# A tower kernel's preparation in another order: one load queue, expert factors on ScalarE, projection weights before the last output chunks

## The chip, the cores and the metric

The kernel runs on one core of a Trainium2 chip. The metric is the device time of one execution in microseconds (us). A core has five engines that run side by side and meet at semaphores: TensorE (PE, matrix products), VectorE (DVE), ScalarE (ACT), GpSimd (POOL) and SyncE (SP, which here only issues transfers). Each runs its own instructions strictly in order, so a wait holds up everything behind it on its engine.

## What is computed

The reference makes 64 tokens of 1024 numbers for each of 32 images from a state-space kernel, puts a class token before them, and runs one attention layer and one linear layer with 16 low-rank experts over it. Cut to what matters:

```python
h = 2 * real(einsum('chn,hnl->chl', C * (A - 1) / log(A), exp(log(A) * t)))   # t = 0..1023
h = concatenate([cls_tok, h], axis=1)                                          # 32 x 65 x 1024
n = layernorm(h)
q, k, v = n @ Wq + bq, n @ Wk + bk, n @ Wv + bv
h = h + softmax_over_heads(q k / sqrt(32)) @ v                                 # attention per token
n = layernorm(h)
h = h + n @ W.T + bias + sum_e coeffs[e] * scales[e] * (n @ A[e].T) @ Bf[e].T
```

## The kernel before, in words

The work falls into a preparation and a pipelined loop. The loop takes 16 groups of 4 tokens (128 rows of token and image); functions take the group's number `n`, and group 0 is the class token. Per group, TensorE makes the tokens (`h_transposed`, L842), turns them (`h_by_token`, L851), projects them to queries, keys and values (`queries_keys_hi`, `queries_keys_lo`, values; L824), computes attention (`scores`, `attention`) and the output layer (`output_first`, `second_half`; L824). Every product is made of a high and a low part of each operand in three passes, so each weight matrix must first be split.

The preparation does this, and folds the experts and the layer norm's mean subtraction into the weights. It treats 14 **units** of 1024 columns, listed in `UNITS`: eight chunks `("w", i)` of the output weight, four `("kv", i)` of the key and value weight, two `("q", i)` of the query weight. Each unit lives in one of four PSUM banks (`BANKS`: 0 is T, 1 is Q, 2 is HT, 3 is F) and goes through five steps:

- `seed(n)` on ScalarE (L687) copies the raw weight into the bank, once the unit that held the bank before has been split (`unit_lo`).
- `expert(n)` on TensorE (L959), for output chunks only, adds the product of the expert factors `lora_a` and `lora_b`: four products, eight instructions in the trace.
- `less_mean(n)` on TensorE (L969) subtracts the mean over input rows, held in `mrow`. `whole(n)` is `expert` and `less_mean`.
- `high(n)` on ScalarE (L695) writes the high part, `low(n)` on VectorE (L1271) the low part; `low` frees the bank.

Three means come before: `mean_high(i)` (ScalarE, L699) and `mean_low(i)` (VectorE, L1275) split what TensorE sums in bank F from `ksum` (output weight, summed by VectorE, L1285, product L997), `kv_sum` (summed by GpSimd, L395, product L1012) and `q_sum` (GpSimd, L395; product L1022). The query weight has four heads per key head; `sum_wq(k)` on VectorE (L1281) sums each of its eight slabs, which pass through a ring of six buffers, so that SP issues slabs 6 and 7 only after `sum_wq(0)` and `sum_wq(1)`.

In between, the preparation makes the tables of the state-space kernel: phases (`arg`) and magnitudes (`mag`) on VectorE, sine and exponential on ScalarE, `products` on VectorE (L1289, L1290), products with the constant maps `part` on TensorE (`to_parts`, L981: first the z and v parts, signalled by `mapped` 1, later the b and a parts, `mapped` 2), copies out of F on ScalarE, and `amplitudes` on GpSimd, which give `u1` and `u2`. From those come group 1's `term` (GpSimd, L499), `powers_first` and `powers_second` (VectorE L1112, L1136; GpSimd L506, L510, L511), whose results `h_transposed(1)` waits for.

The expert factors are scaled by `coeffs * scales` and shifted by their row mean before use: before, ScalarE sums one half of `lora_a`, VectorE the other (L1325), and VectorE scales both (L1332). SP issues all loads of `weights()` in order; ScalarE issues `cst`, `lora_a` and `lora_b` on its own queue (L702 to L704).

The order on every engine is written out by hand, in one `setup` and one `start` function per engine. TensorE's `setup` ends with `whole` of units 9 to 12; its `start` begins with `h_transposed(1)`, `h_by_token(1)` and `cls_projected()`, the first projection, each behind a count of `unit_lo`.

Of the kernel before, what the change touches and what calls it, by code (L numbers as in the profile page):

```python
# [12 lines left out]
P = 128  # L13
C, H, N, L = 32, 64, 64, 1024
K = L // P
# [21 lines left out]
UNITS = [("w", 0), ("w", 1), ("w", 2), ("w", 3), ("w", 4), ("w", 5), ("kv", 3), ("kv", 2), ("kv", 1), ("w", 6),  # L37
         ("kv", 0), ("q", 0), ("q", 1), ("w", 7)]
BANKS = [0, 1, 2, 0, 1, 2, 0, 1, 2, 3, 0, 2, 1, 3]
OPEN = 3  # L40
PROJECTED = 13
# [74 lines left out]
def tower(nc, x, cls, cls_row, wq, wkv, bq, bkv, wt, fbias, fa, fb, const, maps, out):  # L116
    ctx = ExitStack()
    with ctx:
# [182 lines left out]
        with nc.Block() as block:  # L301
            @block.sync
            def _(sp):
# [87 lines left out]
            def _(pool):  # L391
# [17 lines left out]
                def setup():  # L409
# [4 lines left out]
                    pool.wait_ge(args_ready, 1)  # L414
# [4 lines left out]


# [17 lines left out]
                    pool.wait_ge(wq_summed, 2)  # L438
                    tt0(q_sum[:, :], wsum[:, 0, 0:GD], wsum[:, 1, 0:GD], ALU.add)
                    for k in range(2, K - 1):  # L440
                        pool.wait_ge(wq_summed, k + 1)
                        tt0(q_sum[:, :], q_sum[:, :], wsum[:, k, 0:GD], ALU.add)
                    pool.wait_ge(wq_summed, K)
                    g.tensor_tensor(q_sum[:, :], q_sum[:, :], wsum[:, K - 1, 0:GD], ALU.add).then_inc(q_summed, 1)
# [101 lines left out]
                def start():  # L546
# [10 lines left out]
                    cls_queries()  # L557
                    term(3)
                    queries(1)
# [35 lines left out]
            def _(act):  # L595
# [105 lines left out]
                def setup():  # L701
                    act.dma_start(cst[:, :], const).then_inc(const_in, 16)  # L702
                    act.dma_start(lora_a[:, :, :], fa.rearrange("(q p) n -> p q n", p=P)).then_inc(a_in, 16)
                    act.dma_start(lora_b[:, :, :], fb.rearrange("(q p) n -> p q n", p=P)).then_inc(b_in, 16)  # L704
# [5 lines left out]
                    a_.activation(lora_a[:, 0, :], lora_a[:, 0, :], ACT.Copy, accum_out=gate[:, 4:5]).then_inc(lora_summed, 1)  # L710
# [8 lines left out]
                    high(0)  # L719
                    act.wait_ge(args_ready, 1)  # L720
                    a_.activation(arg[:, :, :], arg[:, :, :], ACT.Sin, scale=TWO_PI).then_inc(sines_done, 1)
                    high(1)
                    seed(3)
                    high(2)
                    act.wait_ge(mapped, 1)
                    a_.activation(z[:, :, :], F[:, 512:512 + 2 * H].rearrange("p (i n) -> p i n", i=2), ACT.Copy).then_inc(z_copied, 1)
                    a_.activation(vv[:, :, :, :], F[:, 0:512].rearrange("p (i h b) -> p i h b", i=2, h=HEAD), ACT.Copy).then_inc(v_copied, 1)
                    seed(4)
                    seed(5)
                    high(3)  # L730
                    mean_high(1)
                    high(4)
                    seed(6)
                    seed(7)
                    high(5)
                    high(6)
                    high(7)
# [3 lines left out]
                                  F[:, 512:1024].rearrange("p (i h a) -> p i h a", i=2, h=HEAD), ACT.Copy).then_inc(parts_copied, 1)  # L741
                    seed(8)
                    mean_high(2)
                    high(8)
                    seed(9)
                    seed(10)
                    seed(11)
                    seed(12)
                    high(9)
                    high(10)  # L750
                    high(11)
                    high(12)
# [15 lines left out]
                def start():  # L768
                    setup()
                    h_transposed(1, 1)  # L770
                    seed(13)
                    h_by_token(1, htok[1])
# [35 lines left out]
            def _(pe):  # L808
# [53 lines left out]
                def queries_keys_hi(n, w):  # L862
                    pe.wait_ge(s["hi_done"], n)
                    pe.wait_ge(s["qk_evac"], n)
                    run(queries_keys(group(w))[:2 * K])
# [12 lines left out]
                def scores(n):  # L878
# [3 lines left out]
                    pe.wait_ge(s["kb_ready"], n + 1)  # L882
                    for b in range(B):
# [99 lines left out]
                def setup():  # L983
# [10 lines left out]
                    expert(2)  # L994
# [3 lines left out]
                    m.then_inc(mean_done, 1)  # L998
                    for n in range(3):
# [14 lines left out]
                    whole(6)  # L1014
                    whole(7)
# [3 lines left out]
                    whole(8)  # L1019
# [3 lines left out]
                    for n in range(9, PROJECTED):  # L1023
                        whole(n)

                def start():
                    setup()
                    pe.wait_ge(unit_lo, 11)
                    h_transposed(1, scored=False)
                    pe.wait_ge(unit_lo, 12)  # L1030
# [11 lines left out]
                    pe.wait_ge(s["whole_done"], 2)  # L1042
                    scores(1)
                    pe.wait_ge(unit_lo, PROJECTED + 1)
                    cls_attention()
                    queries_keys_hi(2, 0)
# [62 lines left out]
            def _(dve):  # L1109
# [182 lines left out]
                def setup():  # L1292
# [31 lines left out]
                    dve.wait_ge(a_in, 16)  # L1324
                    v.tensor_reduce(gate[:, 5:6], lora_a[:, 1, :].unsqueeze(1), AX_X, ALU.add).then_inc(lora_summed, 1)  # L1325
# [4 lines left out]
                    dve.wait_ge(lora_shift, 1)  # L1330
                    for q in range(2):
                        v.tensor_scalar(lora_a[:, q, :], lora_a[:, q, :], gate[:, q:q + 1], gate[:, 4 + q:5 + q],  # L1332
                                        ALU.mult, ALU.add).then_inc(lora_scaled, 1)

                    t, a = turns[:, :, :], arg[:, :, :]
                    dve.wait_ge(wt_in[0], 16)
                    tt0(ksum[:, 0, :], stage[:, 0, :], stage[:, 1, :], ALU.add)
                    tt0(t, wide(t_hi, first), power(HEAD), ALU.mult)
                    link0(v.tensor_scalar(a, t, ROUND, ROUND, ALU.add, ALU.subtract))
# [3 lines left out]
                    tt0(t, t, a, ALU.subtract)  # L1343
# [154 lines left out]
```

## Time and profile before

| | us |
|---|---|
| median of 3 runs (550.2 to 552.54) | 550.25 |
| the profiled execution | 549.3 |
| its span, first to last instruction | 547.5 |
| TensorE busy in the span | 502.2 (92%) |
| VectorE busy | 406.8 (74%) |
| ScalarE busy | 217.9 (40%) |
| GpSimd busy | 242.4 (44%) |

All stretches and starts below count from the start of the span; 1.8 us of the profiled execution lie around it. The busy shares are averages over two stages with different limits: the preparation, up to about 90 us, and the loop. "Chain" means the chain of waits, followed back from the last instruction. The granted clock of TensorE is told as a share of its full speed of 2.4 GHz.

### The profile page before, as it was taken

The page shows a single profiled execution, that of the slowest core. Times are in us where ns is not written, and L with a number is a line of the kernel's source. Part 1 is how long each engine was busy: PE and PEld are TensorE (multiplying, and loading weights), DVE is VectorE, ACT ScalarE, POOL GpSimd, SP SyncE. Part 2 cuts the span into 40 slices and gives each one's busy share as a digit, 9 for nine tenths or more (in the row PEclk, how much of TensorE's full clock was granted, in tenths as well). Part 3 has the DMA queues.
Part 4 walks back from the last instruction along what each step waited for, and adds up shares of the span by engine and source line. Part 5 has one row for each costly group of instructions (what it writes and reads, how often), then busy time and mean ns, then how long its engine had stood idle before and what let it go on. Part 6 is the DMA issues. An engine that isn't in the chain of part 4 may idle for free.

```text
span 547.5 us, 11400 instructions
## 1 busy us (share of the span) xinstructions
PE 502.2 (92%) x4610; PEld 457.1 (83%) x4610; DVE 406.8 (74%) x516; ACT 217.9 (40%) x292; POOL 242.4 (44%) x203
## 2 busy tenths in 40 slices
PE   2566967988999999999999999999999999999996
PEld 1223426968999999999999999999999999999996
DVE  3969846449888878778888777778777778887663
ACT  1243555363525265435253643434342525352400
POOL 0007742431576664545857545544352616150322
PEclk9987878999999999999999999999999999999999
DMA  8952200111030212121112121212122120203011
GB/s 347 406 217 56 79 11 1 26 30 40 12 77 20 69 41 57 40 41 49 41 48 51 40 50 40 49 40 50 41 49 51 38 57 29 57 20 65 14 41 48
DMA packets 50013, 34.68 MB, mean 63 GB/s; under 512 B 35856, under 2 KB 44176, under 8 KB 49456
## 3 DMA queue, kind: packets, MB, share of 16 engines
q1 hardware_dynamic: 49280, 31.73, 21.1%
q10 hardware_dynamic: 688, 2.32, 1.1%
q8 instruction: 32, 0.52, 0.4%
q14 instruction: 13, 0.11, 0.1%
HBM read 21.30 MB, written 12.75 MB: 62 GB/s over the span
## 4 chain that ended last, share of the span: by engine, by line
PE 79%; DVE 13%; DMA 3%; ACT 3%; issue 1%; ACTq 0%; DVEq 0%
PE F L824 28%; PE Q L824 27%; PE T L842 6%; PE T L884 4%; DMA lora_b<-in_fb 3%; PE HT L851 2%; PE F L920 2%; PE Q L959 2%; PE F L959 2%; DVE pm L1136 1%; PE F L931 1%; PE T L959 1%; PE T L933 1%; DVE bn L1121 1%; DVE hl L1237 1%
## 5 line engine op out<-in xcount | busy, mean ns | idle before, releaser
L824 PE MATMUL F<-fh,hh 128*128 128x256 f32 x512 | 105.5, 287 | 0.0
L824 PE MATMUL F<-fl,hh 128*128 128x256 f32 x512 | 102.6, 282 | 0.0
L824 PE MATMUL Q<-wh,hh 128*128 128x256 f32 x384 | 88.9, 297 | 0.0
L824 PE MATMUL Q<-wl,hh 128*128 128x256 f32 x384 | 83.2, 282 | 0.0
L824 PEld LDWEIGHTS F<-fh,hh 128*128 128x128 f32 x512 | 78.6, 189 | 1.5
L824 PEld LDWEIGHTS F<-fl,hh 128*128 128x128 f32 x512 | 78.7, 188 | 0.0
L524 POOL TENSOR_TENSOR QA<-qkc,cst 128x1024 f32<-128x1024 f32 x16 | 33.8, 2110 | 94.7 <-DMA qkc<-qk_scratch 82.8
L824 PE MATMUL F<-fh,hl 128*128 128x256 f32 x512 | 68.6, 287 | 0.0
L670 ACT ACTIVATE hh<-hw 128x512 fp32r<-128x512 f32 x32 | 20.2, 632 | 117.9 <-DVE hw L1234 116.5
L824 PEld LDWEIGHTS F<-fh,hl 128*128 128x128 f32 x512 | 64.0, 188 | 0.7
L824 PEld LDWEIGHTS Q<-wh,hh 128*128 128x128 f32 x384 | 63.4, 189 | 1.1
L824 PEld LDWEIGHTS Q<-wl,hh 128*128 128x128 f32 x384 | 63.5, 189 | 0.4
L517 POOL TENSOR_TENSOR stat<-stat,half 128x1 f32<-128x1 f32 x17 | 19.2, 1128 | 91.7 <-DVE stat L1124 91.7
L634 ACT ACTIVATE VB<-vt,cst 128x256 f32<-128x256 f32 x64 | 48.6, 759 | 16.9 <-DVE vt L1168 14.2
L824 PE MATMUL Q<-wh,hl 128*128 128x256 f32 x384 | 51.2, 283 | 0.0
L622 ACT ACTIVATE KB<-qkc,cst 128x256 f32<-128x256 f32 x64 | 32.7, 510 | 39.7 <-DMA qkc<-qk_scratch 38.1
L824 PEld LDWEIGHTS Q<-wh,hl 128*128 128x128 f32 x384 | 47.9, 188 | 0.1
L1253 DVE SCALAR_TENSOR_TENSOR E<-F,stat,htok 128x512 f32<-128x512 f32 x32 | 36.6, 1143 | 15.3 <-PE F L824 13.5
L1121 DVE BATCH_NORM_STATS2 bn<-htok 128x6 f32<-128x512 f32 x64 | 44.5, 695 | 3.0 <-ACT htok L614 0.9
L537 POOL TENSOR_TENSOR htok<-htok,ffn_bias 128x1024 f32<-128x1024 f32 x16 | 38.2, 2389 | 1.3
L499 POOL TENSOR_TENSOR pt<-xc,u 128x1024 f32<-128x1024 f32 x16 | 30.6, 1912 | 13.1 <-DMA xc<-in_x 9.3
L842 PE MATMUL T<-pm,qm 128*128 128x256 f32 x128 | 32.0, 395 | 3.5 <-DVE wl L1271 2.2
(237 smaller groups left out, 881.1 us busy)
## 6 DMA issues: line engine op xcount, KB each, us to landing
out_rows<-E SPq DMA_DIRECT2D x64, 128.0 KB, 2.1
stage<-in_wt SPq DMA_DIRECT2D x4, 1024.0 KB, 10.6
ring<-in_wq SPq DMA_DIRECT2D x8, 512.0 KB, 12.6
qk_scratch<-qk SPq DMA_DIRECT2D x16, 256.0 KB, 3.0
qkc<-qk_scratch SPq DMA_DIRECT2D x16, 256.0 KB, 2.6
wsum<-in_wkv SPq DMA_DIRECT2D x1, 2048.0 KB, 21.4
xc<-in_x SPq DMA_DIRECT2D x32, 64.0 KB, 2.3
lora_a<-in_fa ACTq DMA_DIRECT2D x1, 1024.0 KB, 12.6
```

Of the source, the lines that this page charges most:

```text
L499: g.tensor_tensor(pt[:, :, :, :], xi.unsqueeze(2).to_broadcast([P, R, K, C]), u2[:, at(n), :].unsqueeze(3).to_broadcast([P, R, K, C]), ALU ...
L524: g.tensor_tensor(QA[:, :, :, :], qkc[:, 0, :, :].unsqueeze(2).to_broadcast([P, B, R, D]), mask_q.unsqueeze(1).unsqueeze(3).to_broadcast([ ...
L537: g.tensor_tensor(t, t, ffn_bias[:, :], ALU.add).then_inc(s["h2b_ready"], 1)
L622: m = a_.activation(KB[:, :, q, :], qkc[:, 1, :, :], ACT.Copy, scale=mask_k[:, q:q + 1])
L634: m = a_.activation(VB[:, :, r, 0:G], vt[:, :, :].rearrange("p g n -> p n g"), ACT.Copy, scale=mask_v[:, r:r + 1])
L670: a_.activation(hh[w][:, ks, :], hw[w][:, ks, :], ACT.Copy).then_inc(s["hi2_done"], 1)
L824: m = mm(dst[:, at:at + 256], take(t, k), a[:, k, cols.start + at:cols.start + at + 256], start=(n == 0 and at == 0), stop=(n == 3 * K - 1 ...
L842: m = mm(T[:, 256 * r:256 * r + 256], qm[:, r, :, :].rearrange("p a b -> p (a b)"), pm[:, r, :, :].rearrange("p k c -> p (k c)"), start=Tr ...
L884: m = mm(T[:, P * b:P * b + P], QA[:, b, :, :].rearrange("p r d -> p (r d)"), KB[:, b, :, :].rearrange("p s e -> p (s e)"), start=True, st ...
L959: mm(banks[BANKS[n]][:, 512 * o:512 * o + 512], lora_a[:, q, P * k:P * k + P], lora_b[:, q, 512 * o:512 * o + 512], start=False, stop=Fals ...
L1121: link(v.bn_stats(stats[:, 6 * i:6 * i + 6], t[:, 4 * i:4 * i + 4, :].rearrange("p k a -> p (k a)")))
L1253: signal(v.scalar_tensor_tensor(E[:, at].rearrange("p (a k) -> p a k", k=K), F[:, at].rearrange("p (a k) -> p a k", k=K), rs2, htok[w][:, ...
```

## The change

It touches only the order of things and which engine does a few of them.

- SP issues `cst`, `lora_a`, `lora_b` ahead of the output weight, on the one queue; ScalarE issues none.
- ScalarE sums both halves of `lora_a` and scales and shifts both (Identity with a scale and a bias per partition).
- VectorE does six small 64-element steps (L1360 to L1365) and the magnitudes' argument earlier, and `low(0)` to `low(2)` after `products`; ScalarE does `high(0)` after the sine of `arg`, and `seed(4)`, `seed(5)` before it waits for `mapped` 1.
- GpSimd's `kv_sum` waits for the end of `products` (`base_ready` 3, not `args_ready`), and `q_sum` comes before the amplitudes, not after.
- Units are reordered: the last key and value unit and both query units come ahead of output chunk 6, which with chunk 7 uses bank F; the first projection waits for 12 units, not 13.
- In `start`, half of group 2's projection passes come ahead of group 1's `scores`, `low(12)` and `high(12)` move there, and GpSimd's `queries(1)` comes ahead of `term(3)`.

```diff
-UNITS = [..., ("kv", 3), ("kv", 2), ("kv", 1), ("w", 6), ("kv", 0), ("q", 0), ("q", 1), ("w", 7)]
-BANKS = [0, 1, 2, 0, 1, 2, 0, 1, 2, 3, 0, 2, 1, 3]
+UNITS = [..., ("kv", 3), ("kv", 2), ("kv", 1), ("kv", 0), ("q", 0), ("q", 1), ("w", 6), ("w", 7)]
+BANKS = [0, 1, 2, 0, 1, 2, 0, 1, 2, 0, 2, 1, 3, 3]
-PROJECTED = 13
+PROJECTED = 12
@@ SP, weights(), ahead of the loads of wt; the same three are taken out of ScalarE's setup() @@
+                    sp.dma_start(cst[:, :], const).then_inc(const_in, 16)
+                    sp.dma_start(lora_a[:, :, :], fa.rearrange("(q p) n -> p q n", p=P)).then_inc(a_in, 16)
+                    sp.dma_start(lora_b[:, :, :], fb.rearrange("(q p) n -> p q n", p=P)).then_inc(b_in, 16)
@@ GpSimd, setup(); the steps of q_sum move here, to behind kv_sum @@
-                    pool.wait_ge(args_ready, 1)
+                    pool.wait_ge(base_ready, 3)
@@ ScalarE, setup() @@
-                    a_.activation(lora_a[:, 0, :], lora_a[:, 0, :], ACT.Copy, accum_out=gate[:, 4:5]).then_inc(lora_summed, 1)
+                    for q in range(2):
+                        a_.activation(lora_a[:, q, :], lora_a[:, q, :], ACT.Copy, accum_out=gate[:, 4 + q:5 + q]).then_inc(lora_summed, 1)
+                    act.wait_ge(lora_summed, 2)
+                    act.wait_ge(lora_shift, 1)
+                    for q in range(2):
+                        a_.activation(lora_a[:, q, :], lora_a[:, q, :], ACT.Identity, scale=gate[:, q:q + 1],
+                                      bias=gate[:, 4 + q:5 + q]).then_inc(lora_scaled, 1)
@@ TensorE, setup() @@
                     expert(0)
                     expert(1)
-                    expert(2)
                     pe.wait_ge(ksum_ready, 1)
...
                     m.then_inc(mean_done, 1)
+                    expert(2)
...
                     whole(5)
-                    whole(6)
-                    whole(7)
+                    pe.wait_ge(mean_lo, 2)
                     to_parts(0, tab[:, first, T_B1:T_B2], 0)
                     to_parts(1, arg[:, :, Z_A:Z_V], 512)
                     to_parts(2, arg[:, :, Z_A:Z_V], 768).then_inc(mapped, 1)
-                    whole(8)
+                    whole(6)
+                    whole(7)
...
-                    for n in range(9, PROJECTED):
+                    for n in range(8, PROJECTED + 1):
                         whole(n)
@@ TensorE, start() @@
-                    pe.wait_ge(unit_lo, 11)
+                    pe.wait_ge(unit_lo, 10)
                     h_transposed(1, scored=False)
-                    pe.wait_ge(unit_lo, 12)
+                    pe.wait_ge(unit_lo, 11)
                     h_by_token(1, 1)
...
-                    pe.wait_ge(s["whole_done"], 2)
+                    queries_keys_hi(2, 0, 0, K)
                     scores(1)
...
                     cls_attention()
-                    queries_keys_hi(2, 0)
+                    queries_keys_hi(2, 0, K, 2 * K)
```

The wait for `whole_done` 2 moves into `scores(1)`, behind its other waits. The orders that result, with what an engine waits for in brackets:

- ScalarE, from the sine of `arg` on: sine, high 0, high 1, seed 3, high 2, seed 4, seed 5, [`mapped` 1] copies of z and vv, high 3, seed 6, mean_high 1, high 4, seed 7, high 5, [`mapped` 2] two copies into `tab`, high 6, seed 8, high 7, mean_high 2, seed 9, high 8, seed 10, seed 11, high 9, seed 12, high 10, high 11; then in `start` the two copies of `h_transposed(1)`, high 12, the copy of `h_by_token(1)`, seed 13.
- VectorE, from `args_ready` on: sum_wq 0, `small` 7, products, low 0 to 2, sum_wq 1 to 3, low 3, sum_wq 4 to 7, mean_low 1, low 4, the class token's steps, low 5 to 7, mean_low 2, low 8, powers_first 1, low 9, powers_second 1, low 10, low 11; then in `start` `h_lo(1)`, low 12.

## Rows read from the trace of the kernel before

**Rows 1.** Stretches: length; PE, PEld, DVE, ACT, POOL busy (instructions); granted clock; DMA share; GB/s.

```profile
20.00:30.00 10.00, 10.00 (x20) 4.16 (x19) 9.79 (x9) 0.00 (x0) 0.00 (x0) 1.00 1.04 402
...
40.00:50.00 10.00, 7.01 (x10) 2.72 (x10) 9.83 (x11) 3.56 (x4) 8.71 (x7) 0.60 0.18 53
...
160.00:547.00 387.00, 381.54 (x3874) 371.06 (x3872) 295.00 (x369) 153.05 (x208) 183.66 (x140) 1.00 0.19 44
```

**Rows 2.** Chain that ended last, 0 to 91 us: start, length, what.

```profile
1.67 17.67 DMA lora_b<-in_fb
...
19.43 6.01 PE T L959 x8
...
25.43 3.43 PE Q L959 x8
...
32.30 1.73 PE F L997 x4
...
42.55 1.35 DVE small L1285
...
48.02 1.71 DVE tab L1289
...
49.73 0.61 DVE arg L1290
...
50.47 1.51 PE F L981 x8
...
59.14 0.66 PE Q L969 x2
...
59.80 1.07 PE F L1012 x2
...
75.51 5.29 PE F L959 x8
...
85.03 3.30 PE T L842 x8
...
90.59 0.47 PE Q L824 x4
```

**Rows 3.** Timeline of the SP queue, the key and value weights' issue: start, length.

```profile
2.78 0.67 SPq L355 DMA_DIRECT2D wsum<-in_wkv  x1
```

**Rows 4.** The page's DMA issues: KB each, us from issue to landing.

```profile
wsum<-in_wkv SPq DMA_DIRECT2D x1, 2048.0 KB, 21.4
```

**Rows 5.** Timeline of ScalarE: start, length, instruction, idle before it.

```profile
13.78 1.06 ACT L710 ACTIVATE lora_a<-lora_a 128x1024 f32<-128x1024 f32 x1 [7.00 <-DMA lora_a<-in_fa]
...
14.83 1.01 ACT L687 ACTIVATE T<-stage 128x1024 f32<-128x1024 f32 x1
...
36.04 1.28 ACT L718 ACT_TABLE_LOAD   x1
```

**Rows 6.** Timeline of VectorE, same columns.

```profile
6.76 0.23 DVE L1285 TENSOR_TENSOR small<-cst,phr 128x64 f32<-128x64 f32 x1
...
15.31 1.54 DVE L1332 TENSOR_SCALAR lora_a<-lora_a,gate 128x1024 f32<-128x1024 f32 x2
...
62.23 1.22 DVE L1281 TENSOR_REDUCE wsum<-ring 128x256 f32<-128x1024 f32 x1
...
121.17 1.22 DVE L1174 TENSOR_REDUCE mx<-T 128x32 f32<-128x1024 f32 x1
```

**Rows 7.** Timeline of TensorE, same columns.

```profile
42.67 6.35 PE L959 MATMUL T<-lora_b,lora_a 128*128 128x512 f32 x8 [4.44 <-ACT T L687]
...
111.61 1.99 PE L842 MATMUL T<-pm,qm 128*128 128x256 f32 x8
```

**Rows 8.** Timeline of GpSimd, same columns.

```profile
52.37 0.38 POOL L425 TENSOR_SCALAR small<-z 128x64 f32<-128x64 f32 x1 [3.19 <-ACT z L726]
...
59.61 0.73 POOL L405 TENSOR_TENSOR u<-u,mag 128x256 f32<-128x256 f32 x1
...
79.26 1.26 POOL L511 TENSOR_TENSOR qm<-qm,pt 128x512 f32<-128x512 f32 x1
```

More of the change, by code:

```diff
@@ L418, in setup @@
                     g.tensor_tensor(kv_sum[:, :], kv_sum[:, :], wsum[:, K - 1, GD:], ALU.add).then_inc(kv_summed, 1)
+                    pool.wait_ge(wq_summed, 2)
+                    tt0(q_sum[:, :], wsum[:, 0, 0:GD], wsum[:, 1, 0:GD], ALU.add)
+                    for k in range(2, K - 1):
+                        pool.wait_ge(wq_summed, k + 1)
+                        tt0(q_sum[:, :], q_sum[:, :], wsum[:, k, 0:GD], ALU.add)
+                    pool.wait_ge(wq_summed, K)
+                    g.tensor_tensor(q_sum[:, :], q_sum[:, :], wsum[:, K - 1, 0:GD], ALU.add).then_inc(q_summed, 1)
                     sm = lambda i: small[:, i, :]
@@ L436, in setup @@
                     amplitudes(first, vv, mag[:, :, 0:8], 0)
[L438 to L444, printed above, removed]
                     pool.wait_ge(parts_copied, 2)
@@ L557, in start @@
                     cls_queries()
+                    queries(1)
                     term(3)
-                    queries(1)
                     powers_first(3)
@@ L724, in setup @@
                     high(2)
+                    seed(4)
+                    seed(5)
                     act.wait_ge(mapped, 1)
@@ L741, in setup @@
                                   F[:, 512:1024].rearrange("p (i h a) -> p i h a", i=2, h=HEAD), ACT.Copy).then_inc(parts_copied, 1)
+                    high(6)
                     seed(8)
+                    high(7)
                     mean_high(2)
+                    seed(9)
                     high(8)
-                    seed(9)
                     seed(10)
                     seed(11)
+                    high(9)
                     seed(12)
-                    high(9)
                     high(10)
                     high(11)
-                    high(12)
                 def late_waves(r):
@@ L770, in start @@
                     h_transposed(1, 1)
+                    high(12)
+                    h_by_token(1, htok[1])
                     seed(13)
-                    h_by_token(1, htok[1])
                     cls_keys()
@@ L860, in cls_projected, with queries_keys_hi @@
                     run(value_passes((c1h, c1l, of_token))).then_inc(s["v_done"], 1)
-                def queries_keys_hi(n, w):
+                def queries_keys_hi(n, w, first_=0, last=2 * K):
                     pe.wait_ge(s["hi_done"], n)
                     pe.wait_ge(s["qk_evac"], n)
-                    run(queries_keys(group(w))[:2 * K])
+                    run(queries_keys(group(w))[first_:last])
                 def queries_keys_lo(n, w):
@@ L1329, in setup @@
                     v.scalar_tensor_tensor(gate[:, 4:6], gate[:, 4:6], -1.0 / L, gate[:, 0:2], ALU.mult, ALU.mult).then_inc(lora_shift, 1)
[L1330 to L1333, printed above, removed]
                     t, a = turns[:, :, :], arg[:, :, :]
+                    v.tensor_tensor(mag[:, :, :], wide(al, first), power(HEAD), ALU.mult).then_inc(mags_ready, 1)
+                    tt0(t, wide(t_hi, first), power(HEAD), ALU.mult)
+                    link0(v.tensor_scalar(a, t, ROUND, ROUND, ALU.add, ALU.subtract))
                     dve.wait_ge(wt_in[0], 16)
                     tt0(ksum[:, 0, :], stage[:, 0, :], stage[:, 1, :], ALU.add)
-                    tt0(t, wide(t_hi, first), power(HEAD), ALU.mult)
-                    link0(v.tensor_scalar(a, t, ROUND, ROUND, ALU.add, ALU.subtract))
                     dve.wait_ge(wt_in[1], 16)
@@ L1370, in setup @@
                     products(a, mag[:, :, :], first, a[:, :, Z_A:], base_ready)
+                    low(0)
                     low(1)
+                    low(2)
                     sum_wq(1)
-                    low(2)
-                    for k in range(2, K - 2):
-                        sum_wq(k)
+                    sum_wq(2)
+                    sum_wq(3)
                     low(3)
+                    sum_wq(4)
+                    sum_wq(5)
                     sum_wq(6)
+                    sum_wq(7)
                     mean_low(1)
-                    sum_wq(7)
                     low(4)
@@ L1389, in setup @@
                     mean_low(2)
+                    low(8)
                     dve.wait_ge(u_ready, 2)
                     powers_first(1)
-                    low(8)
+                    low(9)
                     powers_second(1)
-                    for n in range(9, PROJECTED):
-                        low(n)
+                    low(10)
+                    low(11)
                 def start():
@@ L1399, in start @@
                     h_lo(1, 1)
+                    low(12)
                     variance_first(1, htok[1])
```

39 lines of the change are left out of this document (15 added, 24 removed).

## The prediction

> **What bounds the kernel now.** I read the stretches first. From 160 us on TensorE works 381.54 of 387 us [rows 1]: that loop is full, none of its instructions is changed, so it moves as a block. What can change lies ahead of it. Between 40 and 50 us VectorE is busy 9.83 of 10 us while TensorE is granted 0.60 of its clock [rows 1], so there the engines hand work to each other and none is full for long. The chain of waits says in which order. `lora_b` lands at 19.3, though it was issued at 1.67; then TensorE's experts, the mean of the output weight (32.30 plus 1.73), VectorE's small steps and `products`, the z parts at 50.47, the mean of the key and value weights (59.80), output chunk 6 at 75.51, `h_transposed(1)` at 85.03 and the first projection at 90.59 [rows 2]. From 90.59 on TensorE hardly pauses, so what the preparation saves up to there is what the kernel saves.
>
> **Loads.** All of them run on one queue's order now; the bytes ahead of the key and value weights are the same, so these land as before at 2.78 plus 21.4, 24.2 us [rows 3, 4]. Between 20 and 30 us, with `lora_b` in and SP's queue alone, 402 GB/s came in [rows 1]. At that rate 1 MB (1024 KB) takes 2.6 us. Counting back from 24.2: the four loads of the output weight land at 19.0, 16.4, 13.8 and 11.2, `lora_b` at 8.6 (before 19.3), `lora_a` at 6.0 (before 13.78 [rows 5]), `cst` at 3.4. The output weight's last part comes 1 to 2 us later than before. SP's three more issues, at 0.67 us each by the row beside them [rows 3], could hold the loads behind them up by 2 us if the queue ran empty; it holds more work than that, so I take nothing, and 1 us for the upper end.
>
> **Up to the first mean.** ScalarE sums both halves, 2 x 1.06 [rows 5], by 8.1. VectorE needs 23 small steps from 3.4, at 0.23 and a hand-over [rows 6] 0.25 each: 9.2. ScalarE then scales both, 2 x 1.01 as for a copy of that size [rows 5]: 11.2, which is when the first weights land. So the move to ScalarE itself gains nothing; only the earlier `lora_b` does. Seed 0 takes 1.01: 12.3. Expert 0 comes after an idle TensorE and costs 6.01, expert 1 3.43 [rows 2]: 21.7. VectorE has `ksum` at 19.0 plus two adds of 1.25, 21.5, so neither waits. Products of the mean 1.73: 23.5, against 34.0 before [rows 2], **10.5 us earlier**. The split (1.03 and 1.22 as in the rows of that size) ends at 25.9, expert 2 beside it at 26.9.
>
> The scaling is bounded by the table load, 1.28 [rows 5], if Identity needed another table and Exp then its own again: 0 to 2.6 us; I take 0, since Copy needed none at 13.78. The Trainium skill (ScalarE: Activation LUTs, "Rules for kernel authors") speaks against the move: multiplies and adds belong on VectorE. The rows bear it out in small: VectorE scaled both halves in 1.54 [rows 6]. By the page's price for operands per partition (section "What ACT_TABLE_LOAD costs"), an estimate of 1.23 each, the forecast would be 0.4 us later.
>
> **To the z parts.** Three steps on `arg`, 3.3: 29.2. Then `sum_wq(0)` 1.22 [rows 6], `small` 0.2, `products`. These took 1.71 and 0.61 beside GpSimd's `kv_sum` [rows 2], and a 64-element step took 1.35 there against 0.23 alone [rows 2, 6]. Now `kv_sum` waits for them, so I take 2 x 0.65, with the old 2.3 as upper end: 31.9. The Trainium skill (SBUF — State Buffer, "Who interferes with whom") has the rule behind this: a VectorE instruction with two SBUF inputs and a GpSimd instruction that reads SBUF lock each other out, and the later one waits. By it `products` run free; by the bare rows beside `kv_sum` the sum would be 1.0 longer. `low(0)` 1.2 and seed 3 1.0 follow: 34.1. ScalarE's `high(0)` behind the sine is done by 31.2 and not late. TensorE has idled some 5 us, so expert 3 costs 6.35 as before [rows 7], and `less_mean` 0.66 [rows 2]: 41.1. Z parts 1.51: 42.6, against 51.98 [rows 2], **9.4 earlier**: 1.1 is given back, because `low(0)` now stands behind `products`.
>
> **To the b and a parts.** Units 4 and 5 are seeded before the wait for `mapped` 1, so `whole(4)` follows at once on a running TensorE: 3.43 plus 0.66, 46.7. `kv_sum` is in at about 41 (most of GpSimd's 8.71 us in 40 to 50 [rows 1], from 31.9 on). Mean 1.07: 47.8, against 60.87 [rows 2], **13.1 earlier**. `whole(5)` 4.1: 51.9. The new wait for `mean_low` 1 has in front of it, on VectorE, copies 0.8, `high(3)` 1.0, `low(3)` 1.2, four slab sums 4.6 and itself 0.7: 50.9, so it is covered by 1 us. Parts, 2048 columns at the mean's pace, 2.1: 54.0.
>
> **To the first projection.** ScalarE sets the pace: two copies of 0.6, high 6, seed 8, high 7, mean_high 2, seed 9, high 8 (five of 0.95, one of 0.5): 60.4; a wait of 1.2 for `low(8)`; seed 10, seed 11, high 9, seed 12: 65.4. TensorE then makes chunk 6. With short work ahead of it this took 5.29 [rows 2], and 6.35 at worst [rows 7]; I take 5.8 and 0.66: 71.9. Beside it run high and low 10 and 11, which before stood behind chunk 6. GpSimd's turn: the last slab sum at 50.2, `q_sum` 0.8, z steps and amplitudes 8.0 (52.37 to 60.34 [rows 8]): 59.0. `powers_second(1)` stands behind `low(9)`: 66.9; GpSimd's two last products 2.3 by the one row of 1.26 [rows 8]: 69.2, covered by 2.7 us. `h_transposed(1)` starts at 71.9 against 85.03, **13.1 earlier**, and behind a running TensorE it costs 1.99 [rows 7], not 3.30 [rows 2]: 1.3 more. **Sum: 14.4.**
>
> **Behind it** I cost every edit at nothing. The half of the projection ahead of `scores(1)` puts those at most 1.5 us later; VectorE comes to them only at 121.17, straight from other work (that row shows no idle time before it [rows 6]), and that other work stays. `queries(1)` ahead of `term(3)` helps only the scores, which VectorE hides; `term(3)` is wanted much later. `high(12)` and `low(12)` take the places of seed 13's slack, 2.1 us beside 14 us of projection. Bounds 0 to 1.5.
>
> Against the profiled 549.3 this gives 534.9; the median lies 0.95 higher, so **535.9**.
>
> **Ends.** Upward: table loads 2.6, `h_transposed` at half clock 1.3, chunk 6 0.5, `products` 1.0, some 20 hand-overs not counted, 0.05 each, 1.0, loads 1.0, scores 1.5. Not all come together; about 6: 542. Downward: expert 3 at full clock, 2.9, and chunk 6, where GpSimd stops the gain at 2.7; three quarters of that: 531.5.
>
> **Rivals.**
> *Only the loads' gain lasts.* What the reordering behind the z parts is to give (5.0 us) meets ScalarE's and VectorE's own queues, which are in strict order and close to each other in my table (1.0 at `mean_low` 1). Then 9.4 is left: 540.8. Chance 0.16.
> *The slabs come no earlier.* From the last slab sum to `h_transposed` GpSimd and VectorE need 0.8, 8.0, 1.9, 1.25 and 2.3, 14.3 us, all behind `q_sum` now. If that sum ended at 63.45 as before [rows 6], `h_transposed` starts at 77.8: 5.9 of the 14.4 are lost, 541.8. Against it: six slabs have landed by then and VectorE idles ahead of `low(3)`. Chance 0.06.
> *Slower: the one queue carries half.* At 201 GB/s the 13.3 MB ahead of slab 6 (all loads of `weights()` up to the query bias) are in at 68, slabs 6 and 7 at 74.5 with their issues, the sum at 75.6, `h_transposed` at 89.9. The break-even is 86.3 (85.03 plus the 1.3), that is a last sum at 72.0 or a rate near 210: so 3.6 slower, 553.9. Against it stand the 402 GB/s of SP's queue alone [rows 1]. Chance 0.06, 0.02 of it close to the break-even.
> That the change does nothing at all is not open: `lora_b` is on the chain for 17.67 us [rows 2].
>
> **Chances.** Forecast 0.72. A measurement of this kernel can tell about 0.5% (2.75 us) from no change. Forecast and the first two rivals are faster: 0.94; within 0.02; slower 0.04. The range, 531.5 to 542, takes in the first two rivals and the ends above.
>
> **What would show it.** `lora_b` near 8.6, the first expert at 12.3, mean products ending near 23.5, z parts near 42.6 with expert 3 again at half clock, the key and value mean near 47.8, chunk 6 from about 65 with high 10 and 11 beside it, the first projection near 76. Wrong would be: a table load ahead of the scaling, TensorE waiting for GpSimd's `qm` ahead of `h_transposed(1)`, or loads below 300 GB/s in the first 20 us.

## The result, and the profile after

| | before | after |
|---|---|---|
| median, us | 550.93 (4 runs, 550.2 to 552.54) | 536.08 (4 runs, 534.28 to 536.32) |
| profiled execution, us | 549.3 | 536.12 |
| its span, us | 547.5 | 534.3 |
| VectorE busy, us | 406.8 | 395.7 |

The ratio is 0.9719, 95% interval 0.9687 to 0.9752: faster. The forecast was 535.9, with a range of 531.5 to 542.

First the chain of waits after: start, length, what. Line numbers have moved by a few; L967 is `expert`, L1004 the products of the first mean, L989 `to_parts`, L1020 the second mean, L848 `h_transposed`, L830 the projections.

```profile
2.17 9.98 DMA stage<-in_wt
...
13.35 6.54 PE T L967 x8
19.89 3.43 PE Q L967 x8
23.32 1.73 PE F L1004 x4
...
35.62 5.67 PE T L967 x8
...
41.94 1.45 PE F L989 x8
...
47.54 1.06 PE F L1020 x2
...
66.20 5.73 PE F L967 x8
...
72.60 1.94 PE T L848 x8
...
76.79 13.93 PE Q L830 x120
```

Against [rows 2] each line stands near where the prediction's sum, step by step (its "table"), put it, 0.6 to 1.6 us later:

| | forecast | after | before |
|---|---|---|---|
| expert 0 starts | 12.3 | 13.35 | 19.43 |
| products of the first mean end | 23.5 | 25.05 | 34.03 |
| z parts end | 42.6 | 43.39 | 51.98 |
| products of the second mean end | 47.8 | 48.60 | 60.87 |
| chunk 6 starts, behind seed 12 | 65.4 | 66.20 | 75.51 |
| `h_transposed(1)` starts | 71.9 | 72.60 | 85.03 |
| first projection starts | 76.2 | 76.79 | 90.59 |

The load at the head of the chain is now the output weight, no longer `lora_b`. It lands at 12.15, and the scaling below ends at 12.12: in this execution the two are level, and either would hold seed 0. The page's DMA view gives KB each and us from issue to landing:

```profile
wsum<-in_wkv SPq DMA_DIRECT2D x1, 2048.0 KB, 20.5
...
lora_b<-in_fb SPq DMA_DIRECT2D x1, 1024.0 KB, 8.0
```

`lora_b`, issued at 1.67, lands 8.0 us later, at 9.7; before it took 17.67 us [rows 2]. The key and value weights, issued at 4.48, land at 25.0, where 24.2 was forecast; the loads ahead of them are 1.0 to 1.2 us later than forecast (`lora_a` 7.2 for 6.0, `lora_b` 9.7 for 8.6, the first output weights 12.15 for 11.2). The one queue brings as much as before [rows 1] (stretch as there):

```profile
10.00:20.00 10.00, 6.65 (x9) 2.91 (x10) 8.97 (x9) 5.12 (x5) 0.00 (x0) 1.00 1.01 416
```

In the first 10 us, which hold the start, it is 317 GB/s, above the 300 that the prediction named as a sign against it. On ScalarE's timeline the scaling stands (start, length, instruction, idle before it):

```profile
9.75 2.37 ACT L715 ACTIVATE lora_a<-lora_a,gate 128x1024 f32<-128x1024 f32 x2 [0.37 <-DVE gate L1342]
```

No table load stands ahead of it; the two scalings take 2.37 us, where the sum had 2 x 1.01. VectorE's last slab sum ends at 50.87, where 50.2 was forecast and 63.45 stood before [rows 6]: the rival in which the slabs come no earlier falls.

The first projection starts 13.8 us earlier (90.59 to 76.79), but the span is only 13.2 shorter. The difference arises in the first groups of the loop. The chain of the kernel before has there, of the low passes of group 2's projection and of group 3's `h_transposed`:

```profile
125.69 1.90 PE Q L824 x16
...
144.50 1.97 PE T L842 x8
```

The same two in the chain after:

```profile
112.37 2.99 PE Q L830 x16
...
132.27 1.97 PE T L848 x8
```

From the first projection to group 3's tokens it took 53.9 us before and 55.5 after, and 1.1 of the 1.6 is the low passes alone. The stretches say why (length; PE, PEld, DVE, ACT, POOL busy; granted clock; DMA share; GB/s), first before, then after:

```profile
120.00:130.00 10.00, 7.66 (x119) 7.19 (x118) 9.32 (x17) 2.83 (x4) 0.55 (x1) 1.00 0.03 5
```

```profile
108.00:111.00 3.00, 0.25 (x3) 0.05 (x1) 2.84 (x5) 2.43 (x3) 0.04 (x1) 1.00 0.00 0
111.00:115.00 4.00, 3.97 (x19) 3.79 (x20) 2.88 (x5) 0.00 (x0) 0.00 (x0) 0.57 0.00 0
```

After, TensorE idles 2.75 of 3 us behind the high passes, waiting for VectorE, and in the next 4 us it is granted 0.57 of its clock. Before, it idled 2.34 us at the same place (122.5 to 124.8) and kept the full clock. From 146 us on the loop is what it was: TensorE busy 383.02 of 388 us, and 1 of the 1.6 us comes back further on.

### The profile page after: what moved, and what is told of

It reads as the page before. It is cut to its first block, busy times and chain, and to the rows that moved or that the text cites. A ratio compares the mean times of both kernels' runs of the same rounds, so it can differ in the third digit from the quotient of the medians.

```text
span 534.3 us, 11404 instructions
## 1 busy us (share of the span) xinstructions
PE 501.8 (94%) x4610; PEld 457.7 (86%) x4610; DVE 395.7 (74%) x513; ACT 221.4 (41%) x296; POOL 244.4 (46%) x203
## 4 chain that ended last, share of the span: by engine, by line
PE 87%; DVE 6%; ACT 3%; DMA 2%; issue 1%; SPq 0%; DVEq 0%; ACTq 0%
PE F L830 33%; PE Q L830 28%; PE T L848 5%; PE T L892 5%; PE HT L857 2%; PE T L967 2%; DMA stage<-in_wt 2%; PE F L928 2%; PE F L967 2%; PE Q L967 1%; PE T L941 1%; PE F L939 1%; PE HT L967 1%; PE F L989 1%; ACT T L690 1%
## 5 line engine op out<-in xcount | busy, mean ns | idle before, releaser
L830 PE MATMUL F<-fh,hh 128*128 128x256 f32 x512 | 105.5, 287 | 0.0
L830 PE MATMUL F<-fl,hh 128*128 128x256 f32 x512 | 102.8, 282 | 0.0
L830 PE MATMUL Q<-wh,hh 128*128 128x256 f32 x384 | 88.9, 297 | 0.0
L527 POOL TENSOR_TENSOR QA<-qkc,cst 128x1024 f32<-128x1024 f32 x16 | 35.8, 2235 | 104.1 <-DMA qkc<-qk_scratch 90.8
L830 PE MATMUL Q<-wl,hh 128*128 128x256 f32 x384 | 83.1, 282 | 0.0
L830 PEld LDWEIGHTS F<-fh,hh 128*128 128x128 f32 x512 | 78.6, 189 | 1.6
L830 PEld LDWEIGHTS F<-fl,hh 128*128 128x128 f32 x512 | 78.8, 189 | 0.0
L830 PE MATMUL F<-fh,hl 128*128 128x256 f32 x512 | 68.7, 287 | 0.0
L830 PEld LDWEIGHTS F<-fh,hl 128*128 128x128 f32 x512 | 64.1, 189 | 0.7
L830 PEld LDWEIGHTS Q<-wh,hh 128*128 128x128 f32 x384 | 63.4, 189 | 1.3 <-ACT hh L611 0.2
L830 PEld LDWEIGHTS Q<-wl,hh 128*128 128x128 f32 x384 | 63.4, 188 | 0.4
L830 PE MATMUL Q<-wh,hl 128*128 128x256 f32 x384 | 52.4, 287 | 0.0
L830 PEld LDWEIGHTS Q<-wh,hl 128*128 128x128 f32 x384 | 49.1, 193 | 0.2
L1208 DVE STREAM_TRANSPOSE ET<-E 128x1024 f32<-128x1024 f32 x16 | 19.9, 1246 | 18.0 <-ACT E L666 18.0
L1182 DVE TENSOR_REDUCE mx<-T 128x32 f32<-128x1024 f32 x16 | 19.6, 1224 | 16.2 <-PE T L892 15.9
```

The source lines that it names most:

```text
L527: g.tensor_tensor(QA[:, :, :, :], qkc[:, 0, :, :].unsqueeze(2).to_broadcast([P, B, R, D]), mask_q.unsqueeze(1).unsqueeze(3).to_broadcast([ ...
L830: m = mm(dst[:, at:at + 256], take(t, k), a[:, k, cols.start + at:cols.start + at + 256], start=(n == 0 and at == 0), stop=(n == 3 * K - 1 ...
L1208: signal(v.transpose(ET[:, :, :].rearrange("p n d -> p (n d)"), E[:, :]), "et_ready", n + 1)
```

## The experiments

The kernels ran in series of up to four, each on one chip beside runs of the kernel before: the changed kernel, ScalarE's part, GpSimd's wait and the first scores in one; the loads from both sides, the units and low 0 in the next; the seeds and the first two steps of the better order in a third; the last step alone. Numbers of seeds, chunks and low parts are those of the changed kernel, if nothing else is said. Where a run is set against the changed kernel of another series, that is a difference of medians across chips; the median of the kernel before lies between 550.31 and 551.44 in the series, so such a difference is sure to about 1 us only.

**The changed kernel again.**

> The changed kernel itself, beside the runs of its variants on the same chip: 536.1 us as measured, within 1.5 us; if TensorE's clock falls at another place in the first groups of the loop, its time moves by up to 2 us from execution to execution, whatever the theory.

535.39 us (5 runs), ratio 0.9715 (0.9692 to 0.9737). Its chain, the yardstick for what follows:

```profile
22.03 1.73 PE F L1004 x4
...
34.32 5.32 PE T L967 x8
...
40.30 1.45 PE F L989 x8
...
64.56 5.56 PE F L967 x8
...
70.78 1.94 PE T L848 x8
...
74.97 14.05 PE Q L830 x120
```

It is the same program as above, but its expert 3 took 5.32 us, not 5.67, and its first projection starts at 74.97, not 76.79. At its head stand `cst`, VectorE's small steps and ScalarE's scaling (9.32 to 11.69), and not the load of the output weight. Between executions such starts move by up to 2 us, so only what is larger, or seen in a row that does not hang on the clock, is told as an effect.

**The loads.** Two runs, one from each side: the changed kernel with the three loads back on ScalarE's queue, and the kernel before with them ahead on SP's.

```diff
@@ the changed kernel; on the kernel before, the same the other way round @@
-                    sp.dma_start(cst[:, :], const).then_inc(const_in, 16)
+                    act.dma_start(cst[:, :], const).then_inc(const_in, 16)
...
```

> The three loads go back to ScalarE's queue, all else as changed. Theory (the load order gives what lies up to the mean's products): lora_b lands near 19.3 again, expert 0 starts at 19.4, the mean's products end near 30.6 instead of 25.1, and 5.5 us come back in full: 541.6. Rival (a later wait, the slabs or GpSimd's part, hides a part): 537 to 540.

> The kernel before with the three loads ahead on SP's queue and nothing else changed. Theory: lora_b lands near 10, the three experts run from 13 on and end near 27, the mean's products end near 28.5 instead of 34.0, and those 5.5 to 6 us reach the end: 544.5. If a third of them is lost in the old order's waits for the slabs or the sums: 546.5.

They took 542.07 us (ratio 0.9843, 0.9804 to 0.9883) and 544.61 us (0.9888, 0.9847 to 0.993). The chain of the first:

```profile
1.19 12.56 DMA lora_a<-in_fa
...
19.76 5.43 PE T L967 x8
...
28.62 1.73 PE F L1004 x4
```

And of the second, the kernel before with the loads ahead:

```profile
12.66 6.30 PE T L959 x8
...
25.82 1.73 PE F L997 x4
...
85.18 13.92 PE Q L824 x120
```

Taking the load order away costs 6.7 us (against 535.39 of the other series), adding it alone gives 6.0; the first mean moves by 6.6 (22.03 to 28.62) and 6.5 (32.30 [rows 2] to 25.82). Nothing later hides a part that could be told, on either side, so the rival with a hidden part falls. One thing is new in the first chain: the head is `lora_a`, which lands at 13.75, and not `lora_b`. With both halves on ScalarE the sums and scalings end only at 18.7, so `lora_a` alone would hold expert 0 at 19.8.

**ScalarE's part.** The sums and the scaling divided as before, the loads as changed.

```diff
-                    for q in range(2):
-                        a_.activation(lora_a[:, q, :], lora_a[:, q, :], ACT.Copy, accum_out=gate[:, 4 + q:5 + q]).then_inc(lora_summed, 1)
+                    a_.activation(lora_a[:, 0, :], lora_a[:, 0, :], ACT.Copy, accum_out=gate[:, 4:5]).then_inc(lora_summed, 1)
...
-                        a_.activation(lora_a[:, q, :], lora_a[:, q, :], ACT.Identity, scale=gate[:, q:q + 1],
-                                      bias=gate[:, 4 + q:5 + q]).then_inc(lora_scaled, 1)
...
+                    v.tensor_reduce(gate[:, 5:6], lora_a[:, 1, :].unsqueeze(1), AX_X, ALU.add).then_inc(lora_summed, 1)
+                    for q in range(2):
+                        v.tensor_scalar(lora_a[:, q, :], lora_a[:, q, :], gate[:, q:q + 1], gate[:, 4 + q:5 + q],
+                                        ALU.mult, ALU.add).then_inc(lora_scaled, 1)
```

> The expert factors are summed and scaled half on VectorE as before, all else as changed. Theory of the prediction (the move to ScalarE is worth nothing, only the earlier load is): 536.1, within 0.7, with expert 0 starting at 13.3 or a little earlier. Rival (the move pays by unloading VectorE): 1.2 for the sum and 1.5 for the scaling then stand ahead of the magnitudes' argument and of the eight-row sum of the output weight, whose end moves from 22.2 to about 23.5 to 24, so the mean's products start behind expert 1 with a wait of about 1 us: 537 to 537.5.

537.16 us, ratio 0.975 (0.9727 to 0.9774), against 535.39 in the same series: 1.8 us, the rival; each of its five runs (537.03 to 538.62) lies above each of the changed kernel's (534.88 to 535.92). VectorE's timeline of this run (start, length, instruction):

```profile
8.69 1.21 DVE L1334 TENSOR_REDUCE gate<-lora_a 128x1 f32<-128x1024 f32 x1
...
10.21 1.53 DVE L1341 TENSOR_SCALAR lora_a<-lora_a,gate 128x1024 f32<-128x1024 f32 x2
...
16.03 6.26 DVE L1287 TENSOR_TENSOR ksum<-ksum,stage 128x1024 f32<-128x1024 f32 x5
22.33 1.22 DVE L1358 TENSOR_TENSOR ksum<-ksum,stage 128x1024 f32<-128x1024 f32 x1
```

The sum and the scaling (1.21 and 1.53) stand ahead of the additions for the first mean, which run without a gap from 14.77 on and end at 23.55. In the changed kernel of this series they end at 21.46, 0.57 us ahead of expert 1's end:

```profile
20.24 1.22 DVE L1358 TENSOR_TENSOR ksum<-ksum,stage 128x1024 f32<-128x1024 f32 x1
```

So the mean's products start 1.6 us later (23.61 against 22.03), and the move to ScalarE pays by clearing VectorE's way.

**GpSimd's wait.** `kv_sum` starts with `args_ready`, as before.

```diff
-                    pool.wait_ge(base_ready, 3)
+                    pool.wait_ge(args_ready, 1)
```

> GpSimd's kv_sum waits for args_ready as before, all else as changed. Theory of the prediction (VectorE's two-input steps wait out GpSimd's): the two products take 1.0 to 1.6 us more together than their 1.2, and everything behind low 0 moves by that: 537.1 to 537.7. Rival (the slack behind products hides it): 536.1.

537.56 us, ratio 0.975 (0.9728 to 0.9772): 2.2 us more, again with every run (537.21 to 538.6) above every one of the changed kernel. VectorE's timeline in this run:

```profile
31.53 0.68 DVE L1297 TENSOR_TENSOR tab<-arg,mag 128x512 f32<-128x512 f32 x1
32.13 1.75 DVE L1298 TENSOR_TENSOR arg<-arg,mag 128x512 f32<-128x512 f32 x1
```

In its chain expert 3:

```profile
36.31 6.77 PE T L967 x8
```

The second product takes 1.75 us instead of 0.69 alone, and the step ahead of the two 0.46 instead of 0.22: VectorE loses 1.3 us beside `kv_sum`, whose five additions take 7.45 us here and 6.66 in the profile after. In this execution, the slowest of the five (538.6), expert 3 also took 6.77 us against 5.32, behind 6.87 us of idle time against 5.56. How much of the other 0.9 us between the medians that makes up is not shown.

**The order around the first scores.**

```diff
-                    queries_keys_hi(2, 0, 0, K)
+                    pe.wait_ge(s["whole_done"], 2)
                     scores(1)
...
-                    queries_keys_hi(2, 0, K, 2 * K)
+                    queries_keys_hi(2, 0)
```

> TensorE's order around the first scores as before (all 32 high passes of group 2's projection behind the class token's attention), all else as changed. Theory: the changed order loses 1.5 us there, because TensorE's idle time ahead of the class token's turned attention grew from 2.34 to 2.78 us and the clock fell right behind it (16 low passes in 3.55 instead of 2.25 us); back in the old order they take 2.25 again and the time is 534.5 to 535. Rival (the clock falls there by its own phase, not by this order): 536, with the 16 low passes still at 3 us or more.

535.33 us, against 535.39: no difference, so the theory falls. The chain of this run:

```profile
110.24 2.73 PE Q L830 x16
...
129.89 1.97 PE T L848 x8
```

The 16 low passes take 2.73 us here (3.29 in the timeline, by which the expectation counts its 2.25 and 3.55), and 55.5 us lie between first projection (74.34) and group 3's tokens. In the run with only the loads moved, which has the old order in full, they lie 55.2 apart (85.18 to 140.40), with the same passes in 3.27, behind an idle time of 2.30 us (2.34 in the kernel before). So the loss at the head of the loop does not come from this reordering: the old order has it too, and the profiled execution of the kernel before was spared. Its 549.3 us is low for that kernel, which took longer in 33 of its 34 executions in these series (548.85 to 553.17).

**The order of the units.** Units, banks and counts as before, with ScalarE's, VectorE's and TensorE's last steps in the order that follows.

```diff
-UNITS = [..., ("kv", 1), ("kv", 0), ("q", 0), ("q", 1), ("w", 6), ("w", 7)]
+UNITS = [..., ("kv", 1), ("w", 6), ("kv", 0), ("q", 0), ("q", 1), ("w", 7)]
```

> Units, banks and counts as before (output chunk 6 ahead of the last key and value unit and the query units), all else as changed. Theory of the prediction (chunk 6 behind the query units takes some 6 us of TensorE off the way of high and low 10 to 12): slower, 539 to 542. Rival (in the changed kernel chunk 6 only moved to the end of the same row of work, and TensorE's wait for ScalarE is what it now stands behind): the same or up to 1.5 us faster, 534.5 to 536.

542.01 us, ratio 0.9844 (0.9805 to 0.9884): 6.6 more than the changed kernel. The chain of this run:

```profile
61.48 6.76 PE F L967 x8
...
70.06 0.87 DVE fl L1279
...
71.20 1.23 DVE pm L1144
...
72.56 1.05 POOL pt L513
...
75.11 3.36 PE T L848 x8
```

Chunk 6, here unit 9, holds TensorE, and with it high 9 to 12 of this run, up to 68.9; only then do its own low part (`fl`, 70.06), `powers_second(1)` (71.20) and GpSimd's two products follow one after the other, and `h_transposed(1)` finds an idle TensorE and takes 3.36 us instead of 1.94. The rival, that chunk 6 only changed its place in one row of work, falls.

But the 6.6 us are not the units' alone. VectorE's order is that of the changed kernel, in which `powers_second(1)` stands behind low 9, and low 9 is now chunk 6's. In the kernel before it stands ahead of chunk 6's low part (76.77 and 82.62). With that order here too, GpSimd's products would be done early, and `h_transposed(1)` would wait for low 9 and low 10 only, which take 1.14 us each from 70.06 on, and could start near 72.5 instead of 75.11. So some 2.6 us of the 6.6 belong to VectorE's order and some 4 to the units: an estimate from these rows, which no run tests.

**Seeds 4 and 5** behind ScalarE's wait for `mapped` 1, as before.

```diff
                     high(2)
-                    seed(4)
-                    seed(5)
                     act.wait_ge(mapped, 1)
...
+                    seed(4)
+                    seed(5)
```

> Seeds 4 and 5 behind ScalarE's wait for mapped 1, as before, all else as changed. Theory of the prediction (whole 4 then follows the z parts at once on a running TensorE, worth the 3.7 us that the table gave between z parts and the second mean): whole 4 starts some 2.5 us after the z parts end and may fall to half clock, 538 to 540. Rival (ScalarE's and VectorE's own order behind it hides the delay): 535.5 to 536.5.

538.92 us, ratio 0.9779 (0.9751 to 0.9807): 3.5 more than the changed kernel's 535.39 of the other series. The chain of this run:

```profile
40.90 1.47 PE F L989 x8
...
44.12 5.40 PE Q L967 x8
```

TensorE idles 1.8 us after the z parts, and expert 4 then needs 5.40 us instead of the 3.49 that it takes right behind them in the changed kernel.

**Low 0 first.**

```diff
+                    high(0)
                     act.wait_ge(args_ready, 1)
                     a_.activation(arg[:, :, :], arg[:, :, :], ACT.Sin, scale=TWO_PI).then_inc(sines_done, 1)
-                    high(0)
...
+                    low(0)
                     sum_wq(0)
...
-                    low(0)
```

> High 0 ahead of the sine and low 0 ahead of the first slab sum and the products, as before, all else as changed. Theory (TensorE idles 5.6 us ahead of expert 3 because low 0 stands behind products): seed 3 starts near 32 instead of 34.5, and 2.0 to 2.5 us reach the end: 533.6 to 534.1. Rival (products then end 1.2 later and the z parts or kv_sum become the wait): 535 to 536.

534.88 us, ratio 0.9706 (0.9667 to 0.9745): no difference that can be told from the changed kernel. The chain shows where the gain went:

```profile
33.01 6.61 PE T L967 x8
...
40.28 1.45 PE F L989 x8
```

Expert 3 starts 1.3 us earlier than the yardstick's 34.32, takes 6.61 instead of 5.32, and the z parts start at 40.28 instead of 40.30. Two stretches of this run (columns as above), and then the second of them in the yardstick:

```profile
36.00:38.00 2.00, 2.00 (x3) 0.74 (x3) 2.00 (x3) 1.04 (x2) 1.84 (x3) 0.50 0.04 16
38.00:40.00 2.00, 2.00 (x5) 0.63 (x3) 1.40 (x2) 0.00 (x0) 1.92 (x2) 0.78 0.83 223
```

```profile
38.00:40.00 2.00, 2.00 (x6) 0.67 (x4) 1.85 (x2) 0.00 (x0) 1.92 (x2) 1.00 0.61 158
```

Here TensorE is granted half its clock up to 38 and 0.78 of it in the next 2 us, there all of it from 38 on. Neither theory named this: not `products` or `kv_sum` took the gain in this execution, but the clock. The medians lie 0.5 us apart, across two series; how much of the 1.3 is left on average is open.

**A better order, in three steps.** First output chunk 6 moves into the idle time ahead of expert 3, in bank F; then low 0 comes first as well; then VectorE's `powers_second(1)` goes ahead of low 10.

```diff
@@ step 1, with the counts and orders that follow; step 2 is the diff of low 0 first @@
-UNITS = [("w", 0), ("w", 1), ("w", 2), ("w", 3), ..., ("q", 0), ("q", 1), ("w", 6), ("w", 7)]
+UNITS = [("w", 0), ("w", 1), ("w", 2), ("w", 6), ("w", 3), ..., ("q", 0), ("q", 1), ("w", 7)]
-                        act.wait_ge(mean_lo, 3)
+                        act.wait_ge(mean_lo, 1 if n == 3 else 3)
...
                     pe.wait_ge(base_ready, 3)
+                    pe.wait_ge(unit_lo, 4)
@@ step 3 @@
-                    low(10)
                     powers_second(1)
+                    low(10)
```

> Output chunk 6 becomes unit 3, in bank F between the first mean and the z parts, where TensorE idles 5.6 us in the changed kernel; the z parts wait for its low part. Theory (chunk 6 stands between seed 12 and the first transposed tokens, and the idle time ahead of expert 3 costs 2 to 3 us of half clock): expert of chunk 6 from about 30, expert of chunk 3 at full clock, z parts near 39 instead of 41 to 42, the first projection about 3 to 4 us earlier, 531.5 to 533. Rival (GpSimd's and ScalarE's rows of work set the first projection, chunk 6 is only beside them): 534.5 to 536.

> As the run with chunk 6 early, and high 0 ahead of the sine, low 0 ahead of the first slab sum and the products. Theory (now that the clock stays up, seed of chunk 3 coming 1.3 us earlier is not eaten by it): 0.5 to 1.0 us less than that run. Rival (the z parts wait for low 3 or the products instead): the same.

> As the run with chunk 6 early and low 0 first, and VectorE's powers_second(1) ahead of low 10 (where VectorE idles 1.5 us) instead of behind it. Theory (with chunk 6 gone, GpSimd's two last products behind powers_second set the first transposed tokens): these start 2 to 2.8 us earlier, at about 63 to 64, and the time is 530.5 to 531.5. Rival (the wait for low 10 to 12 takes their place): 532.5 to 533.5.

Step 1 took 534.59 us (ratio 0.9695, 0.9664 to 0.9727), step 2 533.15 (0.9669, 0.9639 to 0.9698), step 3 530.39 (0.9626, 0.9598 to 0.9655). TensorE's timeline in step 1 (last bracket: idle before, and what ended it):

```profile
28.86 3.70 PE L967 MATMUL F<-lora_b,lora_a 128*128 128x512 f32 x8
...
34.49 3.70 PE L967 MATMUL T<-lora_b,lora_a 128*128 128x512 f32 x8 [1.27 <-ACT T L690]
...
67.28 3.75 PE L848 MATMUL T<-pm,qm 128*128 128x256 f32 x8 [4.76 <-POOL qm L514]
```

Chunk 6 now costs 3.70 us and expert 3 also 3.70: the clock stays up. But `h_transposed(1)` waits 4.76 us for GpSimd's `qm` and then takes 3.75 us instead of 1.99, at half clock, so the first projection gains only 0.8 us (74.17 against 74.97), and the time is the rival's. In step 2 low 0 is worth 1.4 us (534.59 to 533.15, in one series, though the intervals overlap), where it was worth 0.5 in the changed kernel: expert 3 now starts 1.4 us earlier and keeps its 3.6 us, and the first projection starts 1.5 earlier (72.69). In step 3 `h_transposed(1)` starts at 64.41 against 65.79 in step 2 and 67.28 in step 1, 1.4 us earlier than in step 2, where its theory had 2 to 2.8. The median fell by 2.8, but across series and with runs from 528.45 to 532.65; the trace shows 1.4 of it. By the intervals all three steps beat the kernel before; only step 3 lies clear of the changed one (0.9692 to 0.9737) too.

## Why the prediction was right

**Loads: right, and the largest part.** The step gave 10.5 us up to the first mean's products; 9.0 came (34.03 to 25.05), of which the load order alone is 6.5. To that come the 3.43 of expert 2, which now runs behind them, less 0.9: against the run with only the loads moved, expert 0 starts 0.7 us later (13.35 against 12.66) and takes 0.2 longer. The 1.5 us missing from the forecast are 1.05 up to expert 0, where the load and the scaling both end late, and 0.5 in expert 0 itself (6.54 for 6.01). The forecast's rate, from SP's queue alone, held: the one queue brought 416 GB/s, and every load to within 1.2 us of the table, so the slower rival with half the rate falls.

**The move to ScalarE: a wrong sentence in a right sum.** The prediction said that it "gains nothing; only the earlier `lora_b` does". The run with the old division lost 1.8 us. What failed was the comparison: the table had `ksum` ready at 21.5 and expert 1 done at 21.7, a margin of 0.2, and did not ask what happens to that margin when 2.7 us of sums and scaling go back to VectorE. The scaling itself was taken at 1.01 each and took 1.19 (2.37 for two); the estimate from the Trainium skill's price for operands per partition (ScalarE: Activation LUTs, "What ACT_TABLE_LOAD costs"), 1.23, was the nearer one. The table load of the upper end did not come.

**To the z parts: right in time, wrong in what it leaves.** 9.4 was forecast, 8.6 came. The 1.1 us "given back, because `low(0)` now stands behind `products`" were hardly there to be had: with low 0 first the time is 0.5 us less, within what the measurement can tell, and in the profiled execution expert 3 takes as much longer as it starts earlier. `products` without `kv_sum` took 1.20 in the chain (0.60 each) where 1.3 was taken; in the run with the old wait VectorE lost 1.3 us to it. As the Trainium skill has it (SBUF — State Buffer, "Who interferes with whom"), VectorE's two-input steps waited for GpSimd (1.75 us against 0.69), and the slab sums with one input beside `kv_sum` did not (three in 3.46 us).

**Seeds 4 and 5 ahead of the wait: right.** 3.7 between z parts and second mean, 3.7 came (51.98 and 60.87 before, 43.39 and 48.60 after), and undoing it costs 3.5.

**The last part: right.** The table had ScalarE set the pace up to seed 12, then chunk 6, then `h_transposed(1)` at full clock: 13.1 and 1.3. It came as 12.4 and 1.4 (3.30 to 1.94). GpSimd's `qm` was ready at 70.24, 2.4 us ahead, where 2.7 was forecast; that cover is what step 1 of the better order used up. The rival "only the loads' gain lasts" falls with the runs on units and seeds: undone one at a time they cost 6.6 (some 4 of it the units, by the estimate there) and 3.5.

**Behind it: wrong by 0.6.** "Every edit at nothing" held for the order around the first scores, the one edit there that a run undoes. But the block did not move as a block: 13.8 us at the first projection, 13.2 at the end. The premise that TensorE hardly pauses from 90.59 on was too strong: between 120 and 130 us it was busy 7.66 of 10. Most of the difference is the clock behind an idle stretch in the first groups, which both orders have.

**What no run shows.** Undone alone, loads, units, seeds, GpSimd's wait and ScalarE's part cost 6.7, 6.6, 3.5, 2.2 and 1.8, 20.8 together, of a gain of 15, so the parts are not independent, and the sum of the single runs divides the gain among them only roughly. Several edits were never undone alone, and their share is open, among them the six small steps, which stood in the chain before from 42.08 to 47.2, beside `kv_sum`, expert 2 behind the mean's products, `q_sum` ahead of the amplitudes, and `queries(1)` ahead of `term(3)`.

That the forecast came out within 0.2 of the median is luck in part. For the profiled execution the sum gave 534.9, and 536.12 came: 1.2 more, half of it up to the first projection (1.5 lost up to the first mean, 0.9 won back behind it) and half behind. The 0.95 that was added because the median of the kernel before lay above its profiled execution hid this, for the kernel after was profiled in an execution at its median (536.12 and 536.08).

## What to carry to other kernels

Where engines hand work to each other and none is full, write down each engine's order with durations from the trace and walk through it; that found the places of this gain, and the size of each stage within 1.5 us. Before an edit is called worthless, ask which engine it relieves and how small the margin is where that engine's line meets the path. And where a matrix product will meet the low clock, starting it earlier may give little; other work for TensorE ahead of it, as chunk 6 was, keeps the clock up.

## What the runs showed of the hardware that was not expected

How long the low clock lasts differs from execution to execution by more than a microsecond. After the same idle time of 5.56 us expert 3 took 5.32, 5.48, 6.07 and 6.74 us in four runs; three of them (5.32, 5.48, 6.74: the changed kernel, the seeds, the units) give TensorE the same instructions up to there. Where TensorE was busy up to 1.3 us before it, expert 3 took 3.70. So an earlier start on an idle TensorE can be worth nothing in one execution: from 33.01 and from 34.32 it ended at 39.6.

The fall of the clock is not a property of the order alone. The same wait of TensorE for VectorE at the head of the loop, with 2 to 3 us of idle time, was followed by low passes at full clock in the profiled execution of the kernel before (1.90 us in the chain), and by slower ones in all thirteen other profiles (2.7 to 3.4), the one with the old order included. A difference of 1 to 1.5 us between two profiled executions of such a kernel needs a second look before it is explained.
